# Two pair-convolution seams and the entry of the recurrence: earlier loads of two chunks, moments in two parts, one warm-up step without its product

### What does this kernel compute?

```python
# x: (1, 256, 256, 64), float32; weights as inputs
def pair_conv(z):                       # used twice
    zn = layer_norm(z)
    a = mask * sigmoid(zn @ w_ag + b_ag) * (zn @ w_ap + b_ap)
    b = mask * sigmoid(zn @ w_bg + b_bg) * (zn @ w_bp + b_bp)
    p = einsum('bikc,bjkc->bijc', a, b)
    return (layer_norm(p) @ w_z + b_z) * sigmoid(zn @ w_g + b_g)

def recurrence(x):                      # x as (32, 1024, 64)
    wx = einsum('bti,hi->bth', x, W)
    wx = (wx - mean(wx)) * rsqrt(var(wx) + 1e-5) * gamma + beta   # over all 32 * 1024 rows
    y = 0
    for t in range(1024):
        y = sigmoid(wx[:, t] + y @ V.T)
    return all y

x = x + pair_conv(norm(x))
t = x + recurrence(norm(x))
x = t + pair_conv(norm(t))
x = x + experts(norm(x))                # best two of eight experts for each token
```

### What was edited?

At the sixth chunk fetch inside the projection loop the sync engine also loads chunks 6 and 7, ahead of the last three of its stores of b; these two loads wait for chunks 0 and 1 to have been used. The statistics of wx are aggregated in two parts, 56 units and 8 units; the first part is taken ahead of the last eight counts, each average is two products that add up in PSUM, with weights 7/8 and 1/8. The first warm-up step starts from zero, so it becomes a sigmoid of wx with scale and shift on ScalarE alone; the waits for the zeroed start move to where it is read.

```diff
@@ -33,6 +33,9 @@
 YROWS = 2 * R
 YB = N // YROWS
 E = 8
+
+
+EARLY = 2
 
 
 class Scope(ExitStack):
@@ -298,6 +301,9 @@
             store_sum(s + 8)
             if FETCH <= s.n < FETCH + 6:
                 fetch_chunk(s.n - FETCH)
+            if s.n == FETCH + 5:
+                for k in range(6, 6 + EARLY):
+                    load_chunk(sp, k)
 
         def fetch_chunk(k):
             sp.wait_ge(xn_act, G - 7 + k)
@@ -793,7 +799,7 @@
                 sp.sem_inc(seen, 1)
             sp.dma_start(next_x[q][:], out[:, :, q * R:(q + 1) * R, :]).then_inc(next_in[q], 16)
 
-        for k in range(6, CHUNKS):
+        for k in range(6 + EARLY, CHUNKS):
             load_chunk(sp, k)
         for stored_there, count in done["b"] + done["sums"]:
             sp.wait_ge(stored_there, count)
@@ -1035,7 +1041,7 @@
     ROOTS = 4
     NX = 12
     LATE = 9
-    pack = m.sb("pack", [P, 3 * P + 2])
+    pack = m.sb("pack", [P, 4 * P + 2])
     COLS = 5 * C
     conv_pack = m.sb("conv_pack", [P, P + 2 + COLS])
     conv_fold = m.sb("conv_fold", [P, P])
@@ -1051,16 +1057,17 @@
     root = m.sb("root", [P, 4 * T])
     rstd = [m.sb(f"rstd{q}", [P, 4, T]) for q in range(2)]
     batch = m.sb("batch", [P, G, 6])
-    moments = m.sb("moments", [P, 2])
-    means, diff, var = m.sb("means", [P, 1]), m.sb("diff", [P, 1]), m.sb("var", [P, 1])
+    PARTS = [(0, G - G // 8), (G - G // 8, G)]
+    moments = m.sb("moments", [P, 2, 2])
+    means, diff, var = m.sb("means", [P, 1]), m.sb("diff", [P, 2]), m.sb("var", [P, 2])
     inv = m.sb("inv", [P, 1])
     primed = m.sb("primed", [P, 1])
     tp = [m.ps(f"tp{q}") for q in range(2)]
     po = [m.ps(f"po{q}") for q in range(3)]
     pm = m.ps("pm")
     pm2 = m.ps("pm2")
-    center, blocks, average = pack[:, 0:P], pack[:, P:2 * P], pack[:, 2 * P:3 * P]
-    gamma_col, beta_col = pack[:, 3 * P:3 * P + 1], pack[:, 3 * P + 1:]
+    center, blocks, average = pack[:, 0:P], pack[:, P:2 * P], [pack[:, (2 + q) * P:(3 + q) * P] for q in range(2)]
+    gamma_col, beta_col = pack[:, 4 * P:4 * P + 1], pack[:, 4 * P + 1:]
 
     x_in = x_in + [m.sem(f"x_in{q}") for q in range(HERE, NX)]
     loaded, folded, weight_made = m.sem("loaded"), m.sem("folded"), m.sem("weight_made")
@@ -1140,6 +1147,11 @@
                     dve.wait_ge(conv_folded, 1)
                     dve.tensor_scalar(conv_weight[:], pm[:, 0:COLS], 1.0 / C, None, ALU.mult).then_inc(conv_made, 1)
 
+            def aggregate(part):
+                first, last = PARTS[part]
+                dve.wait_ge(batched, last)
+                dve.bn_aggr(moments[:, part, :], batch[:, first:last, :].rearrange("p g f -> p (g f)")).then_inc(end, 1)
+
             for s in range(G + LATE):
                 measure(s)
                 if s == 16:
@@ -1152,25 +1164,26 @@
                 elif s % 4 == 0 and 4 < s <= G:
                     invert(s // 4 - 1)
                 count(s - LATE)
-
-            dve.wait_ge(batched, G)
-            dve.bn_aggr(moments[:], batch[:].rearrange("p g f -> p (g f)")).then_inc(end, 1)
+                if s - LATE == PARTS[0][1]:
+                    aggregate(0)
+
+            aggregate(1)
             dve.wait_ge(averaged, 1)
             dve.tensor_copy(means[:], pm[:, 0:1]).then_inc(end, 1)
-            dve.wait_ge(end, 2)
-            dve.tensor_tensor(diff[:], moments[:, 0:1], means[:], ALU.subtract).then_inc(end, 1)
             dve.wait_ge(end, 3)
+            dve.tensor_tensor(diff[:], moments[:, :, 0], means[:].to_broadcast([P, 2]), ALU.subtract).then_inc(end, 1)
+            dve.wait_ge(end, 4)
             dve.tensor_tensor(diff[:], diff[:], diff[:], ALU.mult).then_inc(end, 1)
-            dve.wait_ge(end, 4)
-            dve.tensor_tensor(var[:], diff[:], moments[:, 1:2], ALU.add).then_inc(end, 1)
+            dve.wait_ge(end, 5)
+            dve.tensor_tensor(var[:], diff[:], moments[:, :, 1], ALU.add).then_inc(end, 1)
             dve.wait_ge(averaged, 2)
             dve.tensor_scalar(inv[:], pm2[:, 0:1], 1e-5, None, ALU.add).then_inc(end, 1)
             dve.wait_ge(inv_made, 1)
             dve.tensor_tensor(scale[:], inv[:], gamma_col, ALU.mult).then_inc(end, 1)
-            dve.wait_ge(end, 7)
-            dve.tensor_tensor(diff[:], means[:], scale[:], ALU.mult).then_inc(end, 1)
             dve.wait_ge(end, 8)
-            dve.tensor_tensor(shift[:], beta_col, diff[:], ALU.subtract).then_inc(end, 1)
+            dve.tensor_tensor(diff[:, 0:1], means[:], scale[:], ALU.mult).then_inc(end, 1)
+            dve.wait_ge(end, 9)
+            dve.tensor_tensor(shift[:], beta_col, diff[:, 0:1], ALU.subtract).then_inc(end, 1)
 
         @block.gpsimd
         def _(pool):
@@ -1185,7 +1198,7 @@
                     pool.tensor_tensor(xn[u % 4][:], xs[u % NX][:].rearrange("p h i c -> p i h c"),
                                        over(rstd[four % 2][:, u % 4, :].rearrange("p (i h) -> p i h", h=H), C),
                                        ALU.mult).then_inc(xn_made, 1)
-            pool.wait_ge(end, 6)
+            pool.wait_ge(end, 7)
             pool.tensor_tensor(inv[:], inv[:], numbers[:, 0:1], ALU.pow).then_inc(inv_made, 1)
 
         @block.tensor
@@ -1219,9 +1232,12 @@
             product(G - 1)
             pe.wait_ge(conv_made, 2)
             pe.wait_ge(end, 1)
-            pe.matmul(pm[:, 0:2], average, moments[:], start=True, stop=True).then_inc(averaged, 1)
-            pe.wait_ge(end, 5)
-            pe.matmul(pm2[:, 0:1], average, var[:], start=True, stop=True).then_inc(averaged, 1)
+            pe.matmul(pm[:, 0:2], average[0], moments[:, 0, :], start=True, stop=False)
+            pe.wait_ge(end, 2)
+            pe.matmul(pm[:, 0:2], average[1], moments[:, 1, :], start=False, stop=True).then_inc(averaged, 1)
+            pe.wait_ge(end, 6)
+            pe.matmul(pm2[:, 0:1], average[0], var[:, 0:1], start=True, stop=False)
+            pe.matmul(pm2[:, 0:1], average[1], var[:, 1:2], start=False, stop=True).then_inc(averaged, 1)
 
         @block.scalar
         def _(act):
@@ -1285,8 +1301,8 @@
 
     def warm_steps(step):
 
-        for k in range(WARM):
-            step(k, STEPS - WARM + k, ring[:, k % 2], ring[:, (k - 1) % 2] if k else start)
+        for k in range(1, WARM):
+            step(k, STEPS - WARM + k, ring[:, k % 2], ring[:, (k - 1) % 2])
 
     def sweep_steps(step, sweep):
 
@@ -1314,8 +1330,6 @@
 
     @block.tensor
     def _(pe):
-        pe.wait_ge(zeroed, 2)
-
         def step(n, k, here, last):
             for q in range(LANES):
                 sh, cols = lane(q)
@@ -1326,6 +1340,7 @@
         warm_steps(step)
 
         def compare(sweep):
+            pe.wait_ge(zeroed, 2)
             pe.wait_ge(check, (sweep + 1) * CHECKS)
             pe.matmul(pc, worst[:], ones_col[:], start=True, stop=True).then_inc(counted, 1)
 
@@ -1351,7 +1366,7 @@
         def step(n, k, here, last):
             for q in range(LANES):
                 sh, cols = lane(q)
-                dve.wait_ge(product, n * LANES + q + 1)
+                dve.wait_ge(product, (n - 1) * LANES + q + 1)
                 dve.scalar_tensor_tensor(pl[q], wx[:, sh * STEPS + k, cols], scale[:], pl[q], ALU.mult, ALU.add
                                          ).then_inc(summed, 1)
 
@@ -1363,6 +1378,7 @@
 
         warm_steps(step)
         dve.wait_ge(y_made, WARM * LANES)
+        dve.wait_ge(zeroed, 2)
         hand_on(start, ring[:, (WARM - 1) % 2]).then_inc(started, 1)
 
         def compare(sweep, before):
@@ -1396,7 +1412,7 @@
         def step(n, k, here, last):
             for q in range(LANES):
                 sh, cols = lane(q)
-                act.wait_ge(summed, n * LANES + q + 1)
+                act.wait_ge(summed, (n - 1) * LANES + q + 1)
                 act.activation(here[:, sh, cols], pl[q], ACT.Sigmoid, bias=shift[:]).then_inc(y_made, 1)
 
         def first_step(n, k, here, last):
@@ -1404,6 +1420,10 @@
                 act.wait_ge(saved[k // SAVE], 16 * SH)
             step(n, k, here, last)
 
+        for q in range(LANES):
+            sh, cols = lane(q)
+            act.activation(ring[:, 0, sh, cols], wx[:, sh * STEPS + STEPS - WARM, cols], ACT.Sigmoid, scale=scale[:],
+                           bias=shift[:]).then_inc(y_made, 1)
         warm_steps(step)
 
         def run(sweep):
@@ -2094,13 +2114,14 @@
     eye = np.eye(H, dtype=np.float32)
     ones = np.ones((H, H), np.float32)
     small = np.eye(C, dtype=np.float32)
-    packed = np.zeros((P, 3 * P + 2), np.float32)
+    packed = np.zeros((P, 4 * P + 2), np.float32)
     packed[:, 0:P] = np.kron(eye, small - np.float32(1.0 / C))
     packed[0:C, P:P + C] = w_in.T
     packed[C:P, P + C:2 * P] = w_in.T
-    packed[:, 2 * P:3 * P] = np.kron(0.5 * ones, small)
-    packed[:, 3 * P] = np.tile(gamma, 2)
-    packed[:, 3 * P + 1] = np.tile(beta, 2)
+    for q, weight in enumerate((7 / 8, 1 / 8)):
+        packed[:, (2 + q) * P:(3 + q) * P] = np.kron(0.5 * weight * ones, small)
+    packed[:, 4 * P] = np.tile(gamma, 2)
```

(1 more changed line is left out.)

### What does the profiler show before the change?

One profiled execution on the slowest core, in us unless ns is written; L12 is line 12 of the kernel. 1 busy time (PEld: TensorE's weight loads), 2 busy tenths in 40 slices (PEclk: granted clock), 3 DMA queues, 4 the chain that ended last, 5 costly groups with the idle time before them and its releaser, 6 DMA issues. The chain is left out here.

```text
span 1780.2 us, 38169 instructions
## 1 busy us (share of the span) xinstructions
PE 1548.6 (87%) x10748; PEld 985.0 (55%) x10748; DVE 1378.9 (77%) x4446; ACT 1198.5 (67%) x3000; POOL 1019.8 (57%) x1778
## 2 busy tenths in 40 slices
PE   6999999998869879789999989897848999999987
PEld 3444458777745568655555568786723333333332
DVE  7999960457979978799999821468958999999985
ACT  6999966433859978578888845335846777777742
POOL 6888850245768700077777710356866777767752
PEclk9999999999989989889999999999968999999999
DMA  4787866599985364058887764799975666666642
GB/s 146 198 225 195 230 172 177 175 314 315 371 273 164 104 267 169 26 172 240 252 248 230 217 198 126 252 311 344 330 232 147 194 199 193 191 195 192 180 138 89
DMA packets 387919, 373.51 MB, mean 210 GB/s; under 512 B 155040, under 2 KB 303264, under 8 KB 385696
## 3 DMA queue, kind: packets, MB, share of 16 engines
q1 hardware_dynamic: 334368, 302.24, 56.2%
q10 hardware_dynamic: 53376, 69.22, 11.6%
HBM read 186.82 MB, written 150.99 MB: 190 GB/s over the span
## 5 line engine op out<-in xcount | busy, mean ns | idle before, releaser
L590 PE MATMUL cp_pv<-conv_weight,cp_zt 64*128 64x320 f32 x2048 | 363.9, 464 | 35.9 <-DVE cp_b_stage L372 26.8
L1664 DVE TENSOR_TENSOR ex_xe<-ex_spread,ex_xd 128x1024 f32<-128x1024 f32 x256 | 300.8, 1217 | 35.2 <-PE ex_spread L1973 35.2
L370 DVE SCALAR_TENSOR_TENSOR a_res<-cp_pv,cp_mask,cp_sig 128x64 f32<-128x64 f32 x1024 | 264.0, 322 | 48.4 <-ACT cp_sig L529 40.7
L529 ACT ACTIVATE cp_sig<-cp_pv 128x384 f32<-128x384 f32 x512 | 242.7, 491 | 72.8 <-PE cp_pv L590 65.5
L590 PEld LDWEIGHTS cp_pv<-conv_weight,cp_zt 64*128 64x128 f32 x2048 | 175.5, 186 | 167.5 <-issue 143.9
L1989 PE MATMUL ex_po<-ex_xe,ex_expert 128*64 128x512 f32 x1024 | 249.5, 608 | 0.0
L828 PE MATMUL cp_pv<-a_res,cc_room 128*128 128x256 f32 x896 | 211.5, 387 | 20.9 <-DMA cc_room<-b_scratch 17.8
L940 POOL TENSOR_TENSOR cc_p<-cc_p,a_res 128x512 f32<-128x512 f32 x112 | 163.8, 1467 | 95.1 <-DVE a_res L909 65.2
L509 ACT ACTIVATE cp_xn<-cp_x,cp_lift,cp_rstd 128x64 f32<-128x64 f32 x512 | 195.8, 438 | 29.5 <-POOL cp_lift L455 29.5
L828 PEld LDWEIGHTS cp_pv<-a_res,cc_room 128*128 128x128 f32 x896 | 172.0, 198 | 45.8 <-DMA cc_room<-b_scratch 26.3
L1816 ACT ACTIVATE ex_xn<-ex_x,ex_lift,ex_rstd 128x64 f32<-128x64 f32 x480 | 171.8, 431 | 11.8 <-POOL ex_lift L1736 11.8
(11 more groups left out here) (212 smaller groups left out, 3135.9 us busy)
## 6 DMA issues: line engine op xcount, KB each, us to landing
gate_scratch<-cp_sig SPq DMA_DIRECT2D x128, 256.0 KB, 2.8
cc_room<-b_scratch SPq DMA_DIRECT2D x128, 256.0 KB, 3.1
ex_xd<-ex_xt SPq DMA_DIRECT2D x256, 128.0 KB, 2.9
b_scratch<-cp_b_stage SPq DMA_DIRECT2D x120, 256.0 KB, 3.9
a_res<-gate_scratch ACTq DMA_DIRECT2D x112, 256.0 KB, 5.4
cp_x<-in_x SPq DMA_DIRECT2D x64, 256.0 KB, 3.4
cc_p<-in_x SPq DMA_DIRECT2D x64, 256.0 KB, 5.4
after_conv<-cc_p ACTq DMA_DIRECT2D x64, 256.0 KB, 4.1
```

The source lines that it names most:

```text
L370: dve.scalar_tensor_tensor(a_res[:, h, :, row], bank[:, h, 3 * C:4 * C], mask_sb[:, h, row:row + 1], sig[u.mod(2)][:, 0, h, i, :], ALU.mul ...
L529: act.activation(sig[u.mod(2)][:, :, :, i, :].rearrange("p k h c -> p h k c"), pv[slot(u, i)][:, :, 0:3 * C].rearrange("p h (k c) -> p h k ...
L590: pe.matmul(pv[slot(u, i)][:, h, 0:COLS], zt[u.mod(2)][half, i * P:(i + 1) * P], weight[half, :], start=True, stop=True).then_inc(v_made, 1)
L1664: dve.tensor_tensor(xe[u.mod(2)][:, :, h, :].rearrange("p e (i t) -> p e i t", t=P)[:, :, i::2, :], spread[:, 2 * k:2 * k + 2, :].rearrang ...
```

### How fast was the old version?

| what | value |
|---|---|
| time, median of 3 | 1783.83 us |
| the profiled execution: its time, its span | 1782.01 us, 1780.2 us |
| busy in the span: PE, DVE, ACT, POOL | 87%, 77%, 67%, 57% |
| first seam: PE idle before chunk 6 of b | 3.64 us |
| second seam: PE idle before chunk 6 of b | 3.85 us |
| second seam: chunk 8 begins on PE | 1057.33 us |
| granted clock of PE, 1047 to 1051 us, 1051 to 1054 us, 1054 to 1057 us, 1057 to 1062 us | 0.85, 0.50, 0.56, 1.00 |
| granted clock of PE, 630 to 640 us, 640 to 654 us | 0.50, 0.99 |

### What was expected?

The prediction took three seams to be bound by engines waiting for a chain, not their own work. Savings of 2.9 + 0.3 + 1.5 = 4.7 us (0.26%) gave 1779.1 us, range 1774.5 to 1783.5.

### What happened to the run time?

New time over old: 0.9929, so faster.

Over 19 runs of each kernel the median fell from 1780.81 us to 1768.69 us, a ratio of 0.9929 with a 95% interval of 0.9917 to 0.9942. The medians differ by 12.1 us; by the ratio it is 0.71% of 1780.81 us, or 12.6 us. The forecast had set out from 1783.83 us, 3.0 us above the median of these 19 runs; that is not why it missed, as the low end of its range stood for a gain of 9.3 us. Gains from here on are worked out from the ratios: the distance of the ratio from one, times the median of the kernel before beside it.

The account below looks back on a forecast made before the run.

Parts of the forecast that it names:

- both seams together: First and second convolution seams: waits move from chunk 6 to chunk 8, counted as 0.3 and 1.5 us saved.
- the clock: Second seam: chunks 6 and 7 ran at half clock; chunk 8 3 us earlier, mostly lost if it drops again; 1.5 taken.
- The chain at the seam: First convolution's seam: the 3.64 us wait ahead of chunk 6 vanishes; chunk 8 waits for a bank ScalarE empties; 0 to 0.5 saved.
- two loads put ahead of them should push them by some 3 us, so ScalarE starts near 275.8: First seam: store issues of 1.5 us each price the push; ScalarE moves from 272.82, chunk 8 begins near 276.7.
- The entry of the recurrence: Recurrence's entry: aggregation saves 1.5 us, the variance's second product returns about 0.3, the warm-up saves 1.7; together 2.9 us.
- the second product of the variance: Recurrence's entry: the extra product in the variance's average gives back about 0.3 us.
- The way to the slower side: Both seams: stores land 5 us later, moved waits drop the clock, costing 2 to 4 us each; 1787 us; slower chance 0.03.

### Why the forecast missed: the gain was over 12 us and not 4.7

**The main cause: two loads of b, 256 KB each, put ahead of the last three stores of b made those stores land only 0.2 to 0.4 us later, and they took away most of a wait of TensorE that in three of the four traced seams of the old order also cost it its clock.** With these loads alone, and the rest as before, the kernel took 1768.34 us against 1777.08, a ratio of 0.9947 or 9.4 us, out of 12.6 us (ratio 0.9929) for the whole change. The forecast had given both seams together 1.8 us. The traces account for 8.2 us of the 9.4: chunk 8 begins 2.7 and 2.5 us earlier at the two seams than it did at full clock, and 3.0 us more at the second, where the clock had fallen; the other 1.2 us lie within the interval of 5.3 to 13.5 us.

**The chain at the seam was read rightly.** The forecast said that the wait would move from ahead of chunk 6 to ahead of chunk 8, which needs a PSUM bank that ScalarE may empty only when the last store of b is in. The trace after shows this: chunks 6 and 7 follow chunk 5 at once, and the wait ahead of chunk 8 is ended at the first seam by ScalarE's first emptied bank (at the second by the load of chunk 8 itself, within 0.2 us of it).

**The step that failed: "two loads put ahead of them should push them by some 3 us, so ScalarE starts near 275.8".** It priced the push by issue times, 1.5 us for each of two, and took it that the landing moves with the issue. Neither held. 1.5 us was the average of three issues that took 0.45, 1.03 and 2.93 us, and the two loads took 0.53 and 0.76 us to issue. At the first seam the issue of the stores in fact began 5.15 us behind chunk 0 against 3.98, and ended 10.29 us behind it (268.50 - 258.21) against 8.48 (267.54 - 259.06): 1.2 to 1.8 us later. Their landing moved by still less: ScalarE started 13.92 us behind chunk 0 against 13.76. At the second seam it was 14.20 against 13.85. The DMA engines had room in the tail of the stores. The loads displaced 1229 small store packets from 7 to 9 us behind chunk 0, and from 9 to 13 us the engines moved 1118 more of them than before: in the kernel before the stores had gone at 1142 packets in a microsecond at first and at 872, 677 and 499 at the end. When all loads from chunk 6 on were held back until the stores had landed, ScalarE started at 12.87 us: these loads in their old place cost the stores 0.9 us, and bringing two of them forward costs 0.2 to 0.4 more. Chunk 8 then starts 2.7 us earlier even where the clock held before, at 15.1 us instead of 17.8, where the forecast saw 0 to 0.5.

The Trainium skill, in "DMA: Bandwidth & Descriptors", Specifications, says that transfers run at line rate from 512 bytes up. The trace agrees: the store packets of 256 bytes reached 287 GB/s in their best microsecond, and the loads nearly alone, in packets of some 1.8 KB at the first seam of the kernel before, 14 to 15 us behind chunk 0, 402 GB/s.

**The second step that was mis-sized: the clock.** The forecast took 3 us at the second seam, from the one trace it had, and halved it for fear that the moved wait would drop the clock again; at the first seam it gave the clock nothing. In the kernel before, the granted clock fell to 0.50 (1.2 GHz) at the second seam after a wait of 3.85 us and stayed at 1.00 at the first after one of 3.64. With the loads in the old order and only the statistics and the warm-up step changed it fell at both, after waits of 3.69 and 3.77 us, and chunk 8 began at 19.4 us at both. After the moved waits of 1.02 to 1.30 us, in the traces of the whole change and of the loads alone, it never fell. What this is worth over many executions was measured by itself: with seven idle products that fill the wait, and no load moved, the kernel took 1772.81 us against 1777.08, a ratio of 0.9975 (0.9951 to 0.9999), which is 4.4 us with an interval from 0.2 to 8.7. The two traces of the old order lose 3.0 and 3.3 us to it. So the clock is worth some 3 to 4 us over both seams, and its exact size stays open. These waits stand in order of their length, so they don't show by themselves that chance plays a part; the time lost does. With the later loads held back until the stores had landed, the waits were 4.92 and 4.89 us, and from chunk 6 to chunk 8 it took 6.36 and 5.25 us, against 3.56 us at full clock. That waits of one length cost different times agrees with the Trainium skill, "TensorE: Matmul & The Clock Gate", Part 1, by which the gate samples activity in periods that run on their own and do not start with the kernel's work.

**The entry of the recurrence came out near its forecast.** Forecast 2.9 us, in the traces 1.6 us from the statistics in two parts (5.48 us down to 3.89 from the last count to the shift) and 1.7 us from the warm-up step without its product (19.81 down to 18.13), and with these two alone the kernel took 1773.82 us against 1777.08, a ratio of 0.9981 (0.9960 to 1.0003): 3.4 us, by itself not clear of no change. The 0.3 us charged for the second product of the variance was 0.2 (from the first difference to the reading of that average 1.42 us against 1.23), and the average of the means gave it back: 0.48 us from the aggregation to the copy of the means against 0.74, since its first product is done before. These two small terms offset each other; the forecast had only the first.

**The way to the slower side did not come up.** The forecast reached 1787 us by stores that land 5 us later and moved waits that drop the clock; they landed 0.2 to 0.4 us later, and the clock stayed at 1.00 behind the moved waits.

What stays open is why the stores run thin at their end in the old order, from 1142 packets in a microsecond to under 900, while they are still queued, and why they do so less with two loads ahead of them. In the 3 us from 9 us behind chunk 0 on the sync engine's queue had an 81% share with the loads ahead against 46% before, but no run varied this alone. Loading more or fewer than two chunks early was not tried either.

### What carries over to other kernels?

Don't price a reordered DMA by its issue time; look at how full the DMA engines are from there to the landing that somebody waits for. Here their rate dipped in that stretch (to 169 GB/s, where the same stores had gone at 287), and two loads put ahead of three stores were nearly free. And count a wait of TensorE twice: for itself, and for what runs at half clock behind it, which one trace may or may not show; filling the wait with idle products, without moving anything, tests for that second part by itself.

### What did the runs show of the hardware that was not expected?

- Waits of TensorE of nearly the same length ended differently: 3.64 us without a fall of the clock, 3.69, 3.77 and 3.85 us with one. The time at half clock behind them varied as well, from 1.6 us lost (chunk 8 at 19.4 instead of 17.8 us) to 3.0 us (20.8), and it differed between two waits of 4.92 and 4.89 us.
- Stores in packets of 256 bytes went at up to 1146 packets in a microsecond and fell to under 900 before they were through; with two loads of 256 KB put ahead of the last three, all of them had landed only 0.2 to 0.4 us later.
- The issue of one 256 KB store took anything from 0.37 to 2.93 us on the sync engine at the first seam, so an average of it is no price.
- A batch-norm aggregation took 1.89 us over 64 groups and 0.37 us over 8.
